# A graph layer with attention mixing and routed experts: mixing tail spread over the edge gather, expert weights loaded after it, raw rows stored for the experts

**Profiler page.** How to read it: one execution, slowest core, us unless ns; L and a number is a source line. 1 busy time by engine, 2 the same in 40 slices (tenths; PEclk the granted TensorE clock), 3 DMA queues, 4 the chain that set the end, 5 groups by cost and what they waited for, 6 DMA issues and landing times.

```text
span 1270.5 us, 20166 instructions
## 1 busy us (share of the span) xinstructions
PE 1048.1 (82%) x5500; PEld 842.4 (66%) x5501; DVE 723.2 (57%) x1612; ACT 599.2 (47%) x1549; POOL 683.1 (54%) x657
## 2 busy tenths in 40 slices
PE   2499959985777778877887668299999999999996
PEld 1277735553566566656665228189999999999995
DVE  8998756663777777787776757632222232223230
ACT  0144425558767776676765613433333333333331
POOL 3657757777777777777777720313333333333331
PEclk8699969997888888888888555599999999999998
DMA  7012123333333333333333789712222222222221
GB/s 164 5 45 79 35 72 104 104 105 104 103 104 105 104 101 104 104 103 102 103 103 106 133 118 402 230 21 34 34 37 38 34 34 34 34 35 38 36 34 17
DMA packets 65708, 108.04 MB, mean 85 GB/s; under 512 B 16717, under 2 KB 47346, under 8 KB 65634
## 3 DMA queue, kind: packets, MB, share of 16 engines
q0 software_dynamic: 33792, 73.27, 25.0%
q1 hardware_dynamic: 28182, 30.14, 7.8%
q10 hardware_dynamic: 3660, 3.80, 0.9%
HBM read 88.77 MB, written 18.37 MB: 84 GB/s over the span
## 4 chain that ended last, share of the span: by engine, by line
PE 59%; issue 11%; DVE 11%; POOL 8%; DMA 7%; ACT 2%; DVEq 2%; ACTq 0%; POOLq 0%
PE ps L733 16%; PE ps L744 16%; PE ps L604 10%; POOL rec_d L493 6%; PE ps L651 5%; DMA arena_c<-y_d,arena_e 5%; PE ps L613 5%; DVE arena_c L1194 4%; POOL arena_c L503 2%; PE ps L682 1%; PE ps L723 1%; PE ps L636 1%; PE ps L689 1%; PE ps L567 1%; PE ps L742 1%
## 5 line engine op out<-in xcount | busy, mean ns | idle before, releaser
L503 POOL DMA_INDIRECT arena_c<-y_d,arena_e x440 | 429.1, 975 | 145.0 <-issue 88.9
L604 PE MATMUL ps<-arena_c,arena_e 128*125 128x256 f32 x880 | 281.1, 445 | 119.6 <-DVE arena_c L1194 79.4
L604 PEld LDWEIGHTS ps<-arena_c,arena_e 128*125 128x125 f32 x880 | 169.9, 212 | 208.4 <-issue 129.6
L1194 DVE TENSOR_TENSOR arena_c<-arena_c,ps 125x256 f32 x440 | 182.9, 416 | 120.0 <-PE ps L604 103.3
L825 ACT ACTIVATE arena_e<-arena_e 128x125 f32<-128x125 bf16 x440 | 201.5, 508 | 90.0 <-PE ps L604 72.6
L527 POOL DMA_INDIRECT out<-arena_a,bn x56 | 88.8, 1586 | 281.7 <-ACT arena_a L969 278.7
L958 ACT ACTIVATE arena_d<-ps,small 128x128 f32<-128x128 f32 x448 | 121.6, 382 | 184.3 <-PE ps L733 184.3
L744 PE MATMUL ps<-arena_c,arena_d 128*128 x896 | 208.4, 386 | 0.0
L744 PEld LDWEIGHTS ps<-arena_c,arena_d 128*128 128x128 f32 x896 | 165.6, 190 | 27.0
L1474 DVE TENSOR_SCALAR arena_a<-ps,small 128x128 f32<-128x128 f32 x112 | 40.8, 405 | 213.4 <-PE ps L723 213.4
L733 PEld LDWEIGHTS ps<-arena_a,arena_d 128*128 128x128 f32 x896 | 106.1, 195 | 2.6 <-DVE arena_a L1474 1.2
(11 more groups left out here) (317 smaller groups left out, 1317.8 us busy)
## 6 DMA issues: line engine op xcount, KB each, us to landing
arena_c<-in_W SPq DMA_DIRECT2D x8, 1024.0 KB, 17.5
arena_a<-in_W SPq DMA_DIRECT2D x8, 1024.0 KB, 13.6
arena_c<-y_d,arena_e POOLq DMA_INDIRECT x440, 2.8
x<-in_x SPq DMA_DIRECT2D x5, 560.0 KB
out<-x ACTq DMA_DIRECT2D x5, 560.0 KB
z_d<-x SPq DMA_DIRECT2D x5, 560.0 KB
y_d<-arena_c SPq DMA_DIRECT2D x15, 125.0 KB
y_d<-arena_a SPq DMA_DIRECT2D x10, 125.0 KB
```

Of the source, the lines that this page charges most:

```text
L503: pool.indirect_dma_start(ring[:, b % GR, :], None, io["y_d"], bass.IndirectOffsetOnAxis(gix[:, b:b + 1], 0)).then_inc(gth[b % GR], 16)
L604: nc.tensor.matmul(pair(b), sel[b % SR], ring[:, b % GR, :], start=True, stop=True).then_inc(g_mm, 1)
L1194: V.tensor_tensor(part, part, pair(b), ALU.add).then_inc(g_acc, 1)
```

**Starting point.**

- time, median of 3 runs: 1271.56 us (1271.07 to 1273.6)
- profiled execution, its own time: 1272.36 us
- its span: 1270.5 us
- mean granted TensorE clock: 0.881
- busy: TensorE matmul, weight load, VectorE, ScalarE, GpSimd: 1048.1, 842.4, 723.2, 599.2, 683.1 us
- chain that ended last: TensorE 59%, issue 11%, VectorE 11%, GpSimd 8%, DMA 7%

**Computes.**

```python
xn = layernorm(x)                                  # x: 3125 x 256 f32
support = segment_sum(edge_weight[:, None] * xn[dst], src, 3125)   # 50000 edges, src sorted into node tiles
x = x + relu(concat([xn, support], 1) @ gnn_W + gnn_b) + mix(xn)
#   mix ends: out = attention / (sum(v) + 1e-15); ft = logmap0(proj(expmap0(out))) @ w_res + b_res
#             fx = proj(expmap0(ft)), which scales each row by min(tanh(norm), maxnorm) / norm
z = layernorm(x)
logits = layernorm(z) @ Wr + br                    # 8 experts, the best 2 of each row
y_e = gelu((layernorm(z) * ln_g[e] + ln_b[e]) @ W1[e] + b1[e]) @ W2[e] + b2[e]
out = x + sum over the 2 chosen e of weight_e * y_e
```

**Change tried.**

- The end of the mixing is done in groups of five tiles (`row_norms`, `row_gains`, `final_rows`, `final_square`, `final_norms`, `final_clip`, `final_tanh`, `final_gains`, `final_add`) inside the segments, which are 30 instead of 28 and now cover all remaining blocks; the 32-block tail is gone.
- No W2 load is issued during the gather; W1 and all of W2 are issued after its last matmul. Both are laid out on the host so that each partition's part of an expert is contiguous (8 KB).
- The logits matmul writes 96 columns (Wr repeated 12 times) instead of 8; later tiles overwrite all but the first 8.
- The rows stored in z_d are raw; their scale and bias go with the gates, and VectorE applies them to the gathered rows of each expert block (`normalise`). The passes over all rows on ScalarE and GpSimd are gone. The z_d stores are issued by ScalarE during the transposes, the output base by SyncE behind the weights; the first scatter waits for it.

```diff
...
+ZG = NE + 2
+ZW = C + ZG
...
+WIDE = 12
...
-GT = 32
-SEG = NT + 3
+SEG = NT + 5
+GU = 5
...
-    return G1 + (EB - GT - G1) * seg // SEG
+    return G1 + (EB - G1) * seg // SEG
...
-        gates = sb("gates", [128, NE * NT])[0:T, :].rearrange("p (t e) -> p t e", t=NT)
+        gates = sb("gates", [128, ZG * NT])[0:T, :].rearrange("p (t e) -> p t e", t=NT)
+        rz, zbias = gates[:, :, NE], gates[:, :, NE + 1]
...
-                sp.dma_start(W2[:, e, :, :], io["W2"][e].rearrange("(k p) c -> p k c", p=128)).then_inc(w2_in, 16)
-
-            sp.wait_ge(ft_ready, 1)
-            for e in range(3):
-                sp.wait_ge(g_acc, EB - GT + 3 + 8 * e)
-                load_w2(e)
-            sp.wait_ge(b_split, 1)
+                sp.dma_start(W2[:, e, :, :], io["W2"][e]).then_inc(w2_in, 16)
+
...
             sp.wait_ge(mixed, 1)
             sp.wait_ge(g_mm, EB)
             for e in range(NE):
-                sp.dma_start(W1[:, e, :, :], io["W1"][e].rearrange("(k p) h -> p k h", p=128)).then_inc(w1_in, 16)
-            load_w2(7)
+                sp.dma_start(W1[:, e, :, :], io["W1"][e]).then_inc(w1_in, 16)
+            for e in (0, 1, 2, 7):
+                load_w2(e)
             sp.wait_ge(n_x, 8)
             load_w2(3)
-
-            z_t = io["z_d"].rearrange("(t p) c -> p t c", p=T)
-            for u in (0, 3, 1, 4, 2):
-                t = 5 * u
-                if t < ZA:
-                    sp.wait_ge(z_put, t + 5)
-                else:
-                    sp.wait_ge(z_put2, t + 5 - ZA)
-                sp.dma_start(z_t[0:112, t:t + 5, 0:C], X[0:112, t:t + 5, :]).then_inc(z_out, 16)
-                sp.dma_start(z_t[112:T, t:t + 5, 0:C], X[112:T, t:t + 5, :]).then_inc(z_out, 16)
-            sp.wait_ge(g_ready, 1)
-            sp.dma_start(z_t[0:112, :, C:ZW], gates[0:112, :, :]).then_inc(g_out, 16)
-            sp.dma_start(z_t[112:T, :, C:ZW], gates[112:T, :, :]).then_inc(g_out, 16)
             sp.wait_ge(n_x, NT)
             for e in range(4, 7):
                 load_w2(e)
+            out_t = io["out"][0:N, :].rearrange("(t p) c -> p t c", p=T)
+            for u in range(5):
+                t = 5 * u
+                sp.dma_start(out_t[0:112, t:t + 5, :], X[0:112, t:t + 5, :]).then_inc(base_out, 16)
+                sp.dma_start(out_t[112:T, t:t + 5, :], X[112:T, t:t + 5, :]).then_inc(base_out, 16)
...
-            pool.wait_ge(z_tr, NT)
-            pool.wait_ge(zb_ready, 1)
-            pool.wait_ge(base_out, 32 * (NT // 5))
-            for t in range(ZA, NT):
-                P.tensor_scalar(X[0:T, t, :], X[0:T, t, :], rz[:, t:t + 1], zbias[:, t:t + 1], ALU.mult, ALU.add).then_inc(z_put2, 1)
...
                 pool.wait_ge(m_y, b + 1)
+                if b == 0:
+                    pool.wait_ge(base_out, 32 * (NT // 5))
                 need(pool, added, 16 * b)
                 pool.indirect_dma_start(io["out"], bass.IndirectOffsetOnAxis(home[:, b:b + 1], 0), ysb[b % 2], None,
...
-            for b in range(EB - GT, EB):
-                sum_edges(b)
             pe.wait_ge(g_acc, EB)
 
 
             def logits(t):
                 pe.wait_ge(z_T, t + 1)
                 for k in range(2):
-                    mm = nc.tensor.matmul(ps[0:T, 7, NE * t:NE * t + NE], zT[t % 2][:, k, :], Wr[:, k, :], start=(k == 0), stop=(k == 1))
+                    mm = nc.tensor.matmul(ps[0:T, 7, NE * t:NE * (t + WIDE)], zT[t % 2][:, k, :],
+                                          Wr[:, k, :].unsqueeze(1).to_broadcast([128, WIDE, NE]), start=(k == 0), stop=(k == 1))
...
             def ex_x(b, s, r):
-                pe.wait_ge(xs_in[s], 16 * (r + 1))
+                need(pe, m_xn, b + 1)
...
+            def row_norms(u):
+                act.wait_ge(a_sq, GU * u + GU)
+                nc.scalar.activation(tmpa[:, five(u)], o2[:, five(u)], ACT.Sqrt).then_inc(o_root, 1)
+
+            def final_square(t):
+                act.wait_ge(ft_ready, t + 1)
+                need(act, f2_ready, t)
+                nc.scalar.activation(junk.rearrange("p (q c) -> p q c", q=4), HC[0:T, 0:4, T * t:T * t + C // 4], ACT.Square,
+                                     accum_out=f2[:, t:t + 1]).then_inc(f2_ready, 1)
+
+            def final_norms(u):
+                act.wait_ge(f2_ready, GU * u + GU)
+                nc.scalar.activation(tmpa[:, five(u)], f2[:, five(u)], ACT.Sqrt).then_inc(f_root, 1)
+
+            def final_tanh(u):
+                act.wait_ge(f_clip, u + 1)
+                nc.scalar.activation(tmpb[:, five(u)], tmpa[:, five(u)], ACT.Tanh).then_inc(f_tanh, 1)
...
+                if s >= GU + 2 and s % GU == 2:
+                    row_norms(s // GU - 1)
...
+                if s >= GU + 3 and s % GU == 3:
+                    for t in range(s - 8, s - 5):
+                        final_square(t)
...
+                if s >= GU + 3 and s % GU == 3:
+                    for t in range(s - 5, s - 3):
+                        final_square(t)
+                    final_norms(s // GU - 1)
...
-
-            act.wait_ge(a_sq, NT)
-            nc.scalar.activation(tmpa, o2, ACT.Sqrt).then_inc(row_out, 1)
-            for t in range(NT):
-                if t % 2 == 1:
-                    select(EB - GT + t // 2 + AH)
-                act.wait_ge(ft_ready, t + 1)
-                need(act, f2_ready, t - 1)
-                nc.scalar.activation(junk[t % 2].rearrange("p (q c) -> p q c", q=4), HC[0:T, 0:4, T * t:T * t + C // 4], ACT.Square,
-                                     accum_out=f2[:, t:t + 1]).then_inc(f2_ready, 1)
-            act.wait_ge(f2_ready, NT)
-            nc.scalar.activation(tmpa, f2, ACT.Sqrt).then_inc(row_out, 1)
-            act.wait_ge(row_in, 5)
-            nc.scalar.activation(tmpb, tmpa, ACT.Tanh).then_inc(row_out, 1)
-            for b in range(EB - GT + NT // 2 + AH, EB):
-                select(b)
-
...
+                if s >= GU + 3 and s % GU == 3:
+                    final_tanh(s // GU - 1)
...
                 if t % 5 == 4:
-                    act.dma_start(out_t[0:112, t - 4:t + 1, :], X[0:112, t - 4:t + 1, :]).then_inc(base_out, 16)
-                    act.dma_start(out_t[112:T, t - 4:t + 1, :], X[112:T, t - 4:t + 1, :]).then_inc(base_out, 16)
+                    act.dma_start(z_t[0:112, t - 4:t + 1, 0:C], X[0:112, t - 4:t + 1, :]).then_inc(z_out, 16)
+                    act.dma_start(z_t[112:T, t - 4:t + 1, 0:C], X[112:T, t - 4:t + 1, :]).then_inc(z_out, 16)
...
-            act.wait_ge(zb_ready, 1)
-            act.wait_ge(base_out, 32 * (NT // 5))
-            for t in range(ZA):
-                nc.scalar.activation(X[0:T, t, :], X[0:T, t, :], ACT.Identity, bias=zbias[:, t:t + 1],
-                                     scale=rz[:, t:t + 1]).then_inc(z_put, 1)
...
                 nc.scalar.activation(owner[g % 2][:, 0:n, 1, :, :], owner[g % 2][:, 0:n, 0, :, :], ACT.Copy, scale=pone[0:T, :]).then_inc(l_own, 1)
+                if g == 0:
+                    act.wait_ge(g_ready, 1)
+                    act.dma_start(z_t[0:112, :, C:ZW], gates[0:112, :, :]).then_inc(g_out, 16)
+                    act.dma_start(z_t[112:T, :, C:ZW], gates[112:T, :, :]).then_inc(g_out, 16)
...
+            def row_gains(u):
+                g = five(u)
+                v.wait_ge(v_eps, GU * u + GU)
+                chain(V.reciprocal(cc_[:, g], epsc[:, g]))
+                chain(V.tensor_scalar(cc_[:, g], cc_[:, g], ATT_EPS, None, ALU.mult))
+                chain(V.tensor_tensor(cc_[:, g], cc_[:, g], cc_[:, g], ALU.mult))
+                v.wait_ge(o_root, u + 1)
+                chain(V.tensor_tensor(tmpa[:, g], tmpa[:, g], cc_[:, g], ALU.mult))
+                chain(V.tensor_scalar(tmpa[:, g], tmpa[:, g], MIN_NORM, None, ALU.max))
+                chain(V.reciprocal(tmpa[:, g], tmpa[:, g]))
+                chain(V.tensor_scalar(tmpa[:, g], tmpa[:, g], REACH, 1.0, ALU.mult, ALU.min))
+                chain(V.tensor_tensor(cc_[:, g], cc_[:, g], tmpa[:, g], ALU.mult))
...
+            def final_rows(t):
+                f = HC[0:T, 0:4, T * t:T * t + C // 4]
+                v.wait_ge(a_out, t + 1)
+                V.scalar_tensor_tensor(f, f, cc_[:, t:t + 1], bres4, ALU.mult, ALU.add).then_inc(ft_ready, 1)
...
+            def final_gains(u):
+                g = five(u)
+                v.wait_ge(f_tanh, u + 1)
+                v.wait_ge(f_clip, u + 1)
+                chain(V.reciprocal(tmpa[:, g], tmpa[:, g]))
+                chain(V.tensor_scalar(tmpb[:, g], tmpb[:, g], MAXNORM, None, ALU.min))
+                chain(V.tensor_tensor(tmpb[:, g], tmpb[:, g], tmpa[:, g], ALU.mult))
...
+            def final_add(t):
+                v.wait_ge(ft_ready, t + 1)
+                V.scalar_tensor_tensor(X4[:, t, :, :], HC[0:T, 0:4, T * t:T * t + C // 4], tmpb[:, t:t + 1], X4[:, t, :, :],
+                                       ALU.mult, ALU.add).then_inc(mix_added, 1)
...
+                if s >= GU + 3 and s % GU == 3:
+                    for f in range(s - 8, s - 5):
```

(192 more changed lines are left out.)

**Effect.** Run time went up by 1.1%.

The changed kernel takes 1287.19 us (median of 8 runs, 1283.22 to 1290.22) against 1271.75 us of the kernel before (8 runs, 1271.07 to 1274.1): a ratio of the means of 1.0114, 95% interval 1.0098 to 1.0129, about 14.5 us slower (the medians lie 15.4 us apart). The profiled execution took 1285.25 us with a span of 1283.1 us and a mean granted clock of 0.896.

The account below looks back on a forecast made before the run. GpSimd was taken to pace the gather, TensorE to bound everything from 827 us. Gather 15, transposes and logits 4, routing 1 and first token fetch 4 make 24 us off 1271.6: 1248 us, range 1237 to 1261.

Parts of the forecast that it names:

- The gather bound by GpSimd at 1.25 us a block, the spread's work within slack, 7 us allowed: End of gather: GpSimd sets the pace; added mixing, about 35 us on VectorE and 20 on ScalarE, costs 7 us.
- The W2 loads make the last landings late, so 17 us and another 4 to 6 come back without them: Last gathers: landings of 8.9 and 19.7 us collide with W2 loads; removal ends the gather 17 us earlier, plus 4 to 6.
- the first two terms: End of the gather: savings without W2 loads, less 7 us of pace lost to the spread mixing; net 15 us gained.
- Transposes and logits, 4 us gained by the clock: 25 tiles after the gather: denser TensorE work may bring the clock back midway, saving 7 to 10 us or none; 4 counted.
- the wide matmul hides behind its weight loads: Logits after the gather: the wider matmul was claimed to add no time, hidden behind its weight loads.
- Routing 1 us: Routing after the logits: VectorE's chain keeps its length, ScalarE comes free a little earlier; 1 us gained.
- first token fetch 4 us: First gather of token rows, 6.8 us while weights were streaming: loads are over sooner, 4 us gained.
- The expert blocks unchanged: From 827 us: TensorE busy throughout, nothing added to it, as a mostly idle VectorE normalises the rows.
- The strongest way to be slower: During the gather: five-tile bursts stall the ring by over 8 us in each group, giving 1280 us; chance of slower 0.04.

**Why the prediction was wrong: a stand in the stores that it left out, a spread that cost more than allowed, and a saving put four times too high.**

The prediction was 1248 us, 24 us faster; measured were 1287.2 us, a ratio of 1.0114.

**Main cause.** The loss has two parts of about equal size. First, ScalarE stands 9.8 and 10.1 us inside two DMA-issuing instructions, the stores of raw rows that the change gave it among the transposes. Its queue and the weight queue take turns (815 packets to 817 in 16 us), weight packets are now 8 KB, and so its 1 KB packets move at 51 a microsecond and not 114. Transposes and logits took 44.5 us and not 30.8. With the old weight layout put back alone the two waits were 3.4 and 4.0 us, the stage took 30.1 us and the kernel lost 10.2 us less (ratio 1.0034); with the stores moved to SyncE alone the stage took 25.6 us, though the time fell by only 7.6 us, as ScalarE then stood 15.6 us in the store of the gates. Second, the mixing spread over the gather slows the gather's pace: block 416 of 440 was issued at 719.3 us and not 707.9, and with the mixing tail alone put back as it was, at 710.4 us, 11.6 us of time less (ratio 1.0023). The two together, 21.8 us, are more than the 14.5 us lost; the savings that were there, 5.1 us by the W2 loads moved among them, could not cover both.

**The gather bound by GpSimd at 1.25 us a block, the spread's work within slack, 7 us allowed.** The possibility was named and its size was too low: the spread cost 9 us of issue time and 11.6 us of the kernel's. It did not show evenly. Between 304 and 620 us the gather issued 245 blocks with the spread and 246 without; between 620 and 720 us 73 and 78. The loss lies in six pauses of GpSimd between 610 and 690 us, 9.0 us above its pace, in which it waited for ring buffers that TensorE frees, while TensorE waited more for VectorE (27.1 us from 620 to 720 us, 17.6 with the tail back). So the work was not within VectorE's slack at the moments where it was put; which of the added operations sets off each pause is not shown.

**The W2 loads make the last landings late, so 17 us and another 4 to 6 come back without them.** This step failed, and it was the largest term of the sum. With W2 moved behind the gather and nothing else changed, the kernel got 5.1 us faster and its last landing still took 13.06 us. The cause was in the data: 23 of 440 blocks are empty and fetch one memory row 128 times, at about 730 to 770 ns a packet and not 159. With their rows kept apart, every landing took 4.4 us at most, the gather of the changed kernel ended 8.8 us earlier and the kernel took 6.7 us less. The overlap of weight loads and late landings in the old trace was read as cause and effect, where the loads added about 5 us.

So the net of the first two terms, put at 15 us gained, was 2.8 us lost at the end of the gather.

**Transposes and logits, 4 us gained by the clock.** The term itself was about right. The granted clock came back to full while the wide matmuls ran (1.00 from 770 to 775 us, where it had been 0.50), a tile took 0.74 us and not 1.15, and with the stores moved off ScalarE the stage took 25.6 us, 5 less than before. That the wide matmul hides behind its weight loads was nearly so: at the half clock a tile took 1.21 us and not 1.15. The step that failed is what was left out: the change had put ScalarE's stores between the copies that feed this stage. The prediction costed transfers by bytes (17 MB at 390 GB/s fit in 80 us, which they did) and never asked what the engine that issues does while many packets of its queue still wait. Nor did the clock last through the stage: behind ScalarE's first stand it was 0.50 again (785 to 790 us).

**Routing 1 us, first token fetch 4 us.** Together they were right, 4.9 us for 5. Routing took 2.4 us less; the fetch landed in 2.76 us and not 6.80, the 4 us forecast, but 1.5 us of them were lost again between its landing and the first expert matmul, a way on which the fetched rows are now normalised. **The expert blocks unchanged:** 443.5 and 444.5 us; the normalisation on VectorE is hidden there, as forecast.

**The strongest way to be slower**, a ring stalled by over 8 us in each group of five tiles, up to 1280 us, was half of what happened: the ring did stall, by 9 us in all and not in each group. The other half, the stand in the stores, was not in the prediction.

**What to carry to other kernels.**

Cost a store not only by its bytes but by its packets and by the packets of the queue it shares the DMA engines with: larger packets in one queue slow the small ones in another, an instruction that issues a DMA can hold its engine (10 us here), and an engine that other engines wait for should not issue into a queue that can fill. When a landing is late, look at the addresses it reads before blaming the traffic beside it; padding indices that all point to one row are slow reads. And after a wait is removed, look at the next small transfer in line: here the gates, 3125 packets of 40 bytes, took over (ScalarE stood 15.6 us in their store) as soon as the row stores were out of the way. Work put into slack by its average (VectorE busy 31 us of 40) can still stop a ring at single moments.

**What the runs showed of the hardware.**

- Two hardware queues that share the DMA engines moved equal numbers of packets: 2283 to 2284 packets in 20 us with 4 KB and 1 KB against 1 KB, 815 to 817 in 16 us with 8 KB against 1 KB (each count with some packets of 4 bytes). A packet held an engine 46 ns at 1 KB, 159 ns at 4 KB, 309 ns at 8 KB.
- A DMA-issuing instruction is not free: with many packets of its queue still to move (that the queue was full is read from this; no record shows its fill) it held ScalarE 9.8 and 10.1 us (15.6 us in the store of the gates, with the row stores on SyncE), and SyncE up to 12.7 us. In the kernel before no such instruction of ScalarE took over 1.05 us between 765 and 789 us.
- A gather of one memory row 128 times took about 730 to 770 ns for a packet of 4 KB (159 ns for distinct rows) and 1.69 to 1.89 us a block, more than the 1.25 us of issue.
- 3125 packets of 40 bytes took 15.4 us to land beside a stream of 1 KB packets, and 6.9 us when the weights were through.
- With logits matmuls 8 columns wide the granted clock stayed at 0.50 from 765 to 785 us, TensorE busy 20 of these 20 us in the kernel before; with 96 columns it reached 1.00 in all five kernels that have them. The width was never changed by itself.
